# Two graph layers on 8 cores: degree chain by columns, first residual and last degree moved forward, last products by halves, own slab finished last but one

## The chip, the cores and the metric

The kernel runs on the 8 cores of one Trainium2 chip, each with the same program and its own rotation of the inputs. The metric is the device time of the slowest core in microseconds (us); lower is better. In the texts PE is the matrix engine (TensorE), ACT is ScalarE, DVE is VectorE, POOL is GpSimd and SP is SyncE, whose queue issues most transfers.

## What is computed

```python
def reference(x, adj, L0_gnn_weight, L0_gnn_bias, L1_gnn_W, L1_gnn_B):   # x 4096x128, adj 4096x4096, symmetric support
    a = adj + eye(4096);  d = rsqrt(sum(a, axis=1))
    h = maximum(layernorm(x), 0)
    x = x + d[:, None] * a * d[None, :] @ (h @ L0_gnn_weight) + L0_gnn_bias
    h = maximum(layernorm(x), 0)
    weights = where(adj < 1, exp(-(1 / adj - 1) ** 2 / 0.5), 0)
    return x + weights @ (h @ L1_gnn_W + L1_gnn_B)
```

All is float32. Each core returns 512 of the 4096 rows, but its layer 1 needs the layer-0 result of all rows, so each core computes layer 0 in full, and reads the whole matrix for that.

## The kernel before

**Slabs, steps, cells.** The 4096 nodes are 32 tiles of 128 and 8 slabs of 512. Slab 7 (`OTHER`) holds the core's own rows. The other 28 tiles are worked off in 14 steps of two tiles (`STEPS`, `STEP_T`); a cell is a 256x256 block. `loads` is the list of transfers into slots of `store`, set out by a planner (`place`), and `work` is PE's list of degree sums, cell products and own products. For each step DVE sums the rows of cells, PE turns the sum into a column (`degree_sums`, L532), and ACT makes from it the inverse root of the degree and scales the step's tiles of `support` (`scale_support`, L680 to L706): estimate by Ln and Exp, one Newton step, all written one column at a time, each sub-step waiting for the whole sub-step before it. PE then multiplies the cells (`cell_products`, L550 for 512 columns, L555 for 256) into eight accumulators `bank[j]`. A product of 512 columns shows as two PE records in the profile, one per pass.

**The last degree.** Step 14 is the own slab, with four columns instead of two. Its sum comes from `own_sum` (L526). After it stand one or two more cell products and the last own products (L569, two pieces of four tiles each); the second piece needs the support tiles that this degree scales. DVE adds the own products to `own_acc` (`add_own_products`, L980), and then makes `droot` and `epsdeg`, the diagonal (L1028), and the first residual.

**Finishing.** In `finish(n)` PE completes slab `ORDER[n]`: two last columns of cells (L550), or for the own slab one product with the identity (L593), and then the residual through the identity (L597), which DVE made (`residual`, L942 to L954). Behind `finish(n)` PE runs `spread_out(n-1)` (L611, variance), `project1(n-2)` (L620) and `layer1(n-3)` (L630), and after the own slab `turn_own` (L605), which waits for ACT's copy of the finished own slab to `mixed_own` (`copy_own`, L736). ACT runs `norm_parts(n)` (L745, L746), `norm_seed(n-1)` (L751, L753) and `edge_stages`; DVE runs `residual(n+1)`, `edge_stages`, `var_out(n-1)` (L961), `give_message(n-2)` (L969) and `refine_rstd(n-1)`.

**Edges.** The weights of layer 1 are computed in place in the matrix's own rows, two tiles (a group) at a time: DVE masks (L907), ACT inverts (`invert_edges`, four instructions, L717 to L722), DVE divides (L913), ACT weighs (`weigh`, L726). `EDGE_TILES` says how many tiles begin at which time; times 15 to 22 are the finishing stages n = 0 to 7. At n = 5 ACT has two groups to invert and one to weigh, nine instructions of 1024 columns in a row.

**The end.** The last slab's layer-1 products are four of 512 columns into `bank[0]`; DVE adds the own rows of x (L1045) and one transfer stores the result (L475).

```python
ORDER = [0, 1, 2, 3, 4, OTHER, 5, 6]
for stage, lag in ((spread_out, 1), (project1, PROJECT_LAG), (layer1, LAYER1_LAG)):   # PE, behind finish(n)
```

Of the kernel before, what the change touches and what calls it, by code (L numbers as in the profile page):

```python
# [22 lines left out]
P = 128  # L23
# [25 lines left out]
LOAD_SEMS = 16  # L49
DEG_BANK = OTHER  # L50
# [22 lines left out]
DEGREE_AT = [2, 5, 4, 4, 5, 5, 6, 6, 6, 3, 4, 3, 2, 1]  # L73
# [6 lines left out]
ORDER = [0, 1, 2, 3, 4, OTHER, 5, 6]  # L80
# [41 lines left out]
def order_of_products():  # L122
# [3 lines left out]
    for s in range(STEPS):  # L126
        for j in range(OTHER):
            if j == (DEGREE_AT[s] if s + 1 < STEPS else OTHER - 1):
                work.append(("degree", s + 1))
# [166 lines left out]
def graph_layers():  # L296
# [22 lines left out]
    with ExitStack() as ctx:  # L319
# [3 lines left out]
        def sem(name):  # L323
# [51 lines left out]
        summed, row_added, row_folded, col_added, degree_out, dlog_ready, dseed_ready, newton, scale_ready, support_ready = map(  # L375
            sem, ("summed", "row_added", "row_folded", "col_added", "degree_out", "dlog_ready", "dseed_ready", "newton", "scale_ready", "support_ready"))
# [64 lines left out]
        def _(sp):  # L441
# [32 lines left out]
            sp.wait_ge(result_ready, 1)  # L474
            sp.dma_start(out_d, result).then_inc(stored, 16)  # L475
            sp.wait_ge(stored, 16)

        @block.tensor
        def _(pe):
# [144 lines left out]
            def layer1(n):  # L624
                j = LAYER1_ORDER[n]
                pe.wait_ge(message_ready, PLACE[j] + 1)
                for t in range(SLAB_T):
                    k = j * SLAB_T + t
                    pe.wait_ge(weighed, k // EDGE_T + 1)
                    last = pe.matmul(bank[0][:, :], message[:, k, :], own[:, k, :], start=n == 0 and t == 0,  # L630
                                     stop=n == SLABS - 1 and t == SLAB_T - 1)
                if n == SLABS - 1:
                    last.then_inc(layer1_done, 1)
# [22 lines left out]
            for n in range(SLABS - 3, SLABS):  # L656
                layer1(n)

        @block.scalar
        def _(act):  # L660
# [14 lines left out]
            def scale_support(step):  # L675
# [12 lines left out]
                act.activation(dhalf[:, tiles], dseed[:, tiles], ACT.Copy, scale=-0.5)  # L688
                for k in columns:
                    last = act.activation(dprod[:, k], dseed[:, k], ACT.Copy, scale=degree[:, k])  # L690
                last.then_inc(newton, 1)
                act.wait_ge(newton, 3 * step + 1)
# [6 lines left out]
                last.then_inc(newton, 1)  # L699
                act.wait_ge(newton, 3 * step + 3)  # L700
                for k in columns:
                    last = act.activation(scale[:, k], dinv[:, k], ACT.Copy, scale=rstd0[:, k])
                last.then_inc(scale_ready, 1)
                act.wait_ge(scale_ready, step + 1)
                for k in range(tiles.start, tiles.stop):
                    last = act.activation(support[:, k, :], support[:, k, :], ACT.Copy, scale=scale[:, k:k + 1])  # L706
# [104 lines left out]
        def _(dve):  # L811
# [123 lines left out]

            def residual(n):

                j, tokens = ORDER[n], xb[n % XB]
                if n == 0:
                    dve.wait_ge(consts_in, 3 * 16)  # L940
                dve.wait_ge(xb_in[n % XB], 16 * (n // XB + 1))
                dve.tensor_tensor(tokens, tokens, bias[0][:, :].unsqueeze(1).to_broadcast([P, SLAB_T, D]), ALU.add).then_inc(biased, 1)  # L942
# [84 lines left out]
            dve.wait_ge(support_ready, STEPS + 1)  # L1027
# [50 lines left out]
```

## Time and profile before

| what | value |
|---|---|
| time, median of 2 runs | 364.68 us (363.56 to 365.79) |
| profiled execution, device time | 361.24 us |
| its span on the slowest core (core 4) | 359.7 us |
| spans of the 8 cores | 355.4 to 359.7 us |
| mean granted PE clock, by core | 0.957 to 0.967 |
| busy on core 4: PE, DVE, ACT | 318.5, 249.8, 153.4 us |

The profiled execution has 1.5 us around its span. In the rows below a time is in us from the span's start, the second number is the length of the row's work, and a bracket at the end of a row gives how long the engine sat idle before it and what ended that.

### The profile page before, as it was taken

To read this page: it belongs to the slowest core of one execution; us is meant where nothing else is said; L and a number is where in the kernel's file an instruction comes from. 1 tells how busy PE (TensorE), PEld (TensorE's weight loads), DVE (VectorE), ACT (ScalarE), POOL (GpSimd) and SP (SyncE) were. 2 spreads that over 40 slices of the span, in tenths; PEclk is the share of its full clock that TensorE was granted. 3 is DMA by queue.
4 is the path that set the end of the run, shared out by engine and by line. 5 is a ranking of instruction groups with operands and counts; after the bars stand their busy time and mean duration, and the time that the engine had idled before them with its cause. 6 is when DMAs were issued, how large, how long until landed. Compare 5 with 4: busy or idle time off the path is not lost.

```text
span 359.7 us, 4664 instructions; the slowest of 8 cores (355.4 to 359.7 us)
## 1 busy us (share of the span) xinstructions
PE 318.5 (89%) x1132; PEld 192.0 (53%) x1132; DVE 249.8 (69%) x430; ACT 153.4 (43%) x352; POOL 2.8 (1%) x20
## 2 busy tenths in 40 slices
PE   5994693894989699999999999999998899899996
PEld 2883341453546455546464756667663565566662
DVE  0289847858686877838988989878703986983440
ACT  3242230030312033030318918998748639749500
POOL 3000000000000000000000000000000000000000
PEclk9998598796999899999999999999999999899999
DMA  8999999999999999999997937446999110100000
GB/s 152 310 331 343 326 341 321 332 336 331 331 273 347 304 290 321 277 287 301 322 326 177 307 121 231 138 154 209 295 325 313 51 39 29 32 0 1 2 0 30
DMA packets 20522, 80.52 MB, mean 224 GB/s; under 512 B 2192, under 2 KB 2704, under 8 KB 14864
## 3 DMA queue, kind: packets, MB, share of 16 engines
q1 hardware_dynamic: 19488, 79.18, 68.7%
q10 hardware_dynamic: 1008, 1.05, 1.4%
q8 instruction: 10, 0.16, 0.2%
q14 instruction: 16, 0.13, 0.2%
HBM read 79.95 MB, written 0.26 MB: 223 GB/s over the span
## 4 chain that ended last, share of the span: by engine, by line
PE 42%; DMA 32%; DVE 13%; issue 5%; ACT 4%; SPq 3%; DVEq 1%; ACTq 0%
DMA store<-adj_cells 32%; PE bank L550 14%; PE bank L555 11%; PE bank L630 7%; PE bank L569 4%; DVE row_part L851 3%; PE bank L620 2%; DVE store L907 2%; DVE row_part L861 1%; DVE store L946 1%; SPq L465 1%; PE bank L611 1%; SPq L443 1%; DVE store L942 1%; PE bank L597 1%
## 5 line engine op out<-in xcount | busy, mean ns | idle before, releaser
L550 PE MATMUL bank<-store,support 128*128 128x512 f32 x300 | 140.0, 606 | 10.6 <-DMA store<-adj_cells 8.9
L550 PEld LDWEIGHTS bank<-store,support 128*128 128x128 f32 x300 | 56.9, 195 | 71.4 <-issue 70.2
L555 PE MATMUL bank<-store,support 128*128 128x256 f32 x296 | 74.0, 401 | 13.1 <-DMA store<-adj_cells 8.4
L555 PEld LDWEIGHTS bank<-store,support 128*128 128x128 f32 x296 | 58.9, 201 | 30.8 <-issue 23.4
L851 DVE TENSOR_TENSOR row_part<-row_part,store 128x1024 f32<-128x1024 f32 x40 | 49.0, 1225 | 17.1 <-DMA store<-adj_cells 14.3
L680 ACT ACTIVATE degree<-bank 128x2 f32<-128x2 f32 (+1 forms) x15 | 2.5, 169 | 131.5 <-PE bank L532 126.5
L569 PE MATMUL bank<-store,support 128*128 128x512 f32 x64 | 29.0, 596 | 2.1 <-ACT support L706 1.5
L630 PE MATMUL bank<-store 128*128 128x512 f32 x64 | 30.1, 619 | 0.0
L913 DVE TENSOR_TENSOR store<-store 128x1024 f32<-128x1024 f32 x16 | 19.2, 1221 | 8.3 <-ACT store L722 8.2
L900 DVE TENSOR_TENSOR store<-store 128x256 f32<-128x256 f32 (+3 forms) x28 | 22.0, 787 | 2.9
L929 DVE TENSOR_TENSOR own_sum<-own_sum,store 128x512 f32<-128x512 f32 x30 | 20.7, 691 | 4.6 <-DMA store<-adj_own 2.2
L897 DVE TENSOR_TENSOR store<-store 128x256 f32<-128x256 f32 (+3 forms) x28 | 21.9, 781 | 1.0 <-DMA store<-adj_cells 1.0
L569 PEld LDWEIGHTS bank<-store,support 128*128 128x128 f32 x64 | 11.9, 190 | 17.0 <-issue 16.9
L630 PEld LDWEIGHTS bank<-store 128*128 128x128 f32 x64 | 12.4, 202 | 13.4 <-issue 13.4
L907 DVE SCALAR_TENSOR_TENSOR store<-store 128x1024 f32<-128x1024 f32 x16 | 19.0, 1220 | 0.0
L720 ACT ACTIVATE store<-store,tiny 128x1024 f32<-128x1024 f32 x16 | 18.2, 1136 | 0.0
L717 ACT ACTIVATE store<-store 128x1024 f32<-128x1024 f32 x16 | 16.8, 1048 | 2.5 <-issue 2.5
L722 ACT ACTIVATE store<-store 128x1024 f32<-128x1024 f32 x16 | 16.9, 1058 | 1.5
L718 ACT ACTIVATE store<-store 128x1024 f32<-128x1024 f32 x16 | 16.7, 1044 | 0.0
L726 ACT ACTIVATE store<-store 128x1024 f32<-128x1024 f32 x16 | 16.1, 1042 | 0.0
L844 DVE TENSOR_TENSOR row_part<-store 128x1024 f32<-128x1024 f32 x9 | 11.0, 1223 | 6.9 <-DMA store<-adj_cells 6.9
L861 DVE TENSOR_TENSOR row_part<-row_part,store 128x512 f32<-128x512 f32 x20 | 13.8, 692 | 2.0
(94 smaller groups left out, 288.1 us busy)
## 6 DMA issues: line engine op xcount, KB each, us to landing
store<-adj_cells SPq DMA_DIRECT2D x38, 1024.0 KB, 14.9
store<-adj_cells SPq DMA_DIRECT2D x46, 256.0 KB, 9.8
store<-adj_own SPq DMA_DIRECT2D x8, 1024.0 KB, 7.2
store<-adj_cells SPq DMA_DIRECT2D x10, 768.0 KB, 12.6
store<-adj_cells SPq DMA_DIRECT2D x14, 512.0 KB, 10.6
store<-x_turned SPq DMA_DIRECT2D x8, 256.0 KB, 7.6
store<-x_tiles SPq DMA_DIRECT2D x5, 256.0 KB, 2.6
store<-x_tiles ACTq DMA_DIRECT2D x3, 256.0 KB, 11.6
```

The costliest lines, as they stand in the source:

```text
L550: last = pe.matmul(bank[j][:, :].rearrange("p (h w) -> p h w", w=W), support[:, k, 0:D], cut, start=first, stop=False, skip_group_check=True)
L555: last = pe.matmul(bank[j][:, half], support[:, k, 0:D], store[:, slot, a, :], start=first and n == 0, stop=False, skip_group_check=True)
L569: last = pe.matmul(bank[OTHER][:, :], support[:, k, 1:D + 1], own[:, k, :], start=k == pieces[0] * PIECE_K, stop=k == (pieces[-1] + 1) * P ...
L630: last = pe.matmul(bank[0][:, :], message[:, k, :], own[:, k, :], start=n == 0 and t == 0, stop=n == SLABS - 1 and t == SLAB_T - 1)
L720: act.activation(t, t, ACT.Ln, bias=tiny[:, :]).then_inc(edge_log, 1)
L851: add = dve.tensor_tensor(pair, pair, c[:, at:at + 2], ALU.add)
L861: add = dve.tensor_tensor(half[0], half[0], c[:, at], ALU.add)
L897: dve.tensor_tensor(out, out, c[:, :, 0, :], ALU.add).then_inc(col_added, 1)
L900: dve.tensor_tensor(out, out, c[:, :, 1, :], ALU.add).then_inc(summed, 1)
L907: dve.scalar_tensor_tensor(edge_tiles(q), edge_tiles(q), 1.0, edge_tiles(q), ALU.is_lt, ALU.mult).then_inc(masked, 1)
L913: dve.tensor_tensor(edge_tiles(q), edge_tiles(q), recip[q % RECIPS], ALU.mult).then_inc(divided, 1)
L929: dve.tensor_tensor(own_sum[:, :], own_sum[:, :], own[:, k, :], ALU.add).then_inc(own_summed, 1)
```

## The change

It has five parts. The degree chain on ACT waits column by column instead of sub-step by sub-step. The last degree sum stands one cell product earlier in PE's list (`DEGREE_AT`). On DVE the first residual (its bias add now a function of its own, `add_bias`) stands ahead of the last own add and the diagonal. The own slab is finished in place 6 instead of 5 (`ORDER`). The last slab's products are written as two halves of 256 columns into two banks, each with its own DVE add and its own store. The planner's loads and slots are the same before and after.

```diff
-DEGREE_AT = [2, 5, 4, 4, 5, 5, 6, 6, 6, 3, 4, 3, 2, 1]
+DEGREE_AT = [2, 5, 4, 4, 5, 5, 6, 6, 6, 3, 4, 3, 2, 5]
-ORDER = [0, 1, 2, 3, 4, OTHER, 5, 6]
+ORDER = [0, 1, 2, 3, 4, 5, OTHER, 6]
-            if j == (DEGREE_AT[s] if s + 1 < STEPS else OTHER - 1):
+            if j == DEGREE_AT[s]:
...
-            sp.wait_ge(result_ready, 1)
-            sp.dma_start(out_d, result).then_inc(stored, 16)
-            sp.wait_ge(stored, 16)
+            for n, half in enumerate(HALVES):
+                sp.wait_ge(result_ready, n + 1)
+                sp.dma_start(out_d[:, half], result[:, half]).then_inc(stored, 16)
+            sp.wait_ge(stored, 2 * 16)
...
+            def last_products():
+                j = LAYER1_ORDER[SLABS - 1]
+                pe.wait_ge(message_ready, PLACE[j] + 1)
+                pe.wait_ge(weighed, ((j + 1) * SLAB_T - 1) // EDGE_T + 1)
+                for half, place_of in zip(HALVES, (bank[0], bank[3])):
+                    for t in range(SLAB_T):
+                        k = j * SLAB_T + t
+                        last = pe.matmul(place_of[:, half], message[:, k, :], own[:, k, half], start=place_of is bank[3] and t == 0,
+                                         stop=t == SLAB_T - 1, skip_group_check=True)
                     last.then_inc(layer1_done, 1)
...
                 for k in columns:
-                    last = act.activation(dstep[:, k], dprod[:, k], ACT.Identity, scale=dhalf[:, k], bias=threehalves[:, :])
-                last.then_inc(newton, 1)
-                act.wait_ge(newton, 3 * step + 2)
+                    act.wait_ge(multiplied_up, k.stop)
+                    act.activation(dstep[:, k], dprod[:, k], ACT.Identity, scale=dhalf[:, k], bias=threehalves[:, :]).then_inc(stepped, 1)
                 for k in columns:
-                    last = act.activation(dinv[:, k], dstep[:, k], ACT.Copy, scale=dseed[:, k])
-                last.then_inc(newton, 1)
-                act.wait_ge(newton, 3 * step + 3)
+                    act.wait_ge(stepped, k.stop)
+                    act.activation(dinv[:, k], dstep[:, k], ACT.Copy, scale=dseed[:, k]).then_inc(inverse_ready, 1)
...
-            for s in own_steps:
-                if s >= STEPS:
-                    add_own_products(s)
-            dve.wait_ge(scale_ready, STEPS + 1)
+            add_bias(0)
+            dve.wait_ge(inverse_ready, TILES)
             dve.tensor_tensor(droot[:, :], degree[:, :], dinv[:, :], ALU.mult).then_inc(eps_ready, 1)
             dve.tensor_scalar(epsdeg[:, :], degree[:, :], EPS, None, ALU.mult).then_inc(eps_ready, 1)
             dve.wait_ge(eps_ready, 2)
             dve.wait_ge(support_ready, STEPS + 1)
+            residual(0)
+            for s in own_steps:
+                if s >= STEPS:
+                    add_own_products(s)
...
-            dve.tensor_tensor(result, bank[0][:, :], x1_own, ALU.add).then_inc(result_ready, 1)
+            dve.tensor_tensor(result[:, first], bank[0][:, first], x1_own[:, first], ALU.add).then_inc(result_ready, 1)
+            dve.tensor_tensor(x1_own[:, second], bank[0][:, second], x1_own[:, second], ALU.add).then_inc(x1_ready, 1)
+            dve.wait_ge(x1_ready, 2)
+            dve.wait_ge(layer1_done, 2)
+            dve.tensor_tensor(result[:, second], bank[3][:, second], x1_own[:, second], ALU.add).then_inc(result_ready, 1)
```

PE around the last degree sum, before. `bank7` is the own slab's accumulator, `own_sum` the sum behind the last degree.

```order
L550 MATMUL bank3<-store,support 128x512 x2
L555 MATMUL bank4<-store,support 128x256 x4
L550 MATMUL bank5<-store,support 128x512 x2
L526 MATMUL bank7<-ones,own_sum 128x1 x4
L555 MATMUL bank6<-store,support 128x256 x4
L569 MATMUL bank7<-store,support 128x512 x8
L550 MATMUL bank0<-store,support 128x512 x4
```

The same place after:

```order
L554 MATMUL bank3<-store,support 128x512 x2
L559 MATMUL bank4<-store,support 128x256 x4
L530 MATMUL bank7<-ones,own_sum 128x1 x4
L554 MATMUL bank5<-store,support 128x512 x2
L559 MATMUL bank6<-store,support 128x256 x4
L573 MATMUL bank7<-store,support 128x512 x8
L554 MATMUL bank0<-store,support 128x512 x4
```

The degree sum has moved ahead of the product into `bank5`; two cell products now stand between it and the own products.

ACT from the norm parts of slab 4 (`bank4`) to the copy of the own slab (`own_sum<-bank7`), before:

```order
L745 ACTIVATE store<-bank4 128x512
L746 ACTIVATE store<-bank4 128x512
L751 ACTIVATE vlog<-var 128x4
L753 ACTIVATE vseed<-vlog 128x4
L726 ACTIVATE store<-store 128x1024 x2
L736 ACTIVATE own_sum<-bank7 128x512
```

The same stretch after:

```order
L729 ACTIVATE store<-store 128x1024
L730 ACTIVATE store<-store 128x1024
L732 ACTIVATE store<-store,tiny 128x1024
L734 ACTIVATE store<-store 128x1024
L729 ACTIVATE store<-store 128x1024
L730 ACTIVATE store<-store 128x1024
L732 ACTIVATE store<-store,tiny 128x1024
L734 ACTIVATE store<-store 128x1024
L738 ACTIVATE store<-store 128x1024
L748 ACTIVATE own_sum<-bank7 128x512
```

The copy of the own slab stood before the nine edge instructions of n = 5, and now stands right behind them.

DVE at the end of the degree chain, before:

```order
L980 TENSOR_TENSOR own_acc<-own_acc,bank7 128x512
L1024 TENSOR_TENSOR droot<-degree,dinv 128x32
L1025 TENSOR_SCALAR epsdeg<-degree 128x32
L1028 TENSOR_TENSOR row_part<-ident,dinv 128x512
L942 TENSOR_TENSOR store<-store,bias0 128x512
L946 SCALAR_TENSOR_TENSOR store,token_sum<-store,droot,support 128x128 x4
```

The same place after:

```order
L954 TENSOR_TENSOR store<-store,bias0 128x512
L1040 TENSOR_TENSOR droot<-degree,dinv 128x32
L1041 TENSOR_SCALAR epsdeg<-degree 128x32
L964 SCALAR_TENSOR_TENSOR store,token_sum<-store,droot,support 128x128 x4
L968 TENSOR_SCALAR token_mean<-token_sum 128x4
L972 TENSOR_TENSOR store<-store,token_mean 128x512
L998 TENSOR_TENSOR own_acc<-own_acc,bank7 128x512
L1048 TENSOR_TENSOR row_part<-ident,dinv 128x512
```

The add that waits for the last own products, and the diagonal, have moved behind the whole first residual.

## Rows read from the trace of the kernel before

**Rows 1.** Spans and mean granted PE clock of the two longest cores

```profile
core 2: 359.5 us, clock 0.962
core 4: 359.7 us, clock 0.957
```

**Rows 2.** Timeline of PE on core 4, from the last degree on: start, length

```profile
263.98 0.95 PE L526 MATMUL bank<-ones,own_sum 128*128 128x1 f32 x8
...
266.60 3.60 PE L569 MATMUL bank<-store,support 128*128 128x512 f32 x8
271.71 3.67 PE L569 MATMUL bank<-store,support 128*128 128x512 f32 x8 [1.51 <-ACT support L706]
...
280.42 1.13 PE L597 MATMUL bank<-ident,store 128*128 128x128 f32 x8 [1.60 <-DVE store L954]
281.39 3.60 PE L550 MATMUL bank<-store,support 128*128 128x512 f32 x8
284.82 1.05 PE L597 MATMUL bank<-ident,store 128*128 128x128 f32 x8
```

**Rows 3.** Timeline of ACT on core 4, the last degree chain

```profile
266.98 1.22 ACT L694 ACTIVATE dstep<-dprod,threehalves,dhalf 128x1 f32<-128x1 f32 x4 [0.37 <-ACT dprod L690]
...
270.18 1.28 ACT L706 ACTIVATE support<-support,scale 128x129 f32<-128x129 f32 x4
```

**Rows 4.** Timeline of DVE on core 4, own add, residuals, first divide and a variance

```profile
275.56 0.69 DVE L980 TENSOR_TENSOR own_acc<-own_acc,bank 128x512 f32<-128x512 f32 x1 [15.65 <-PE bank L569]
...
280.19 0.69 DVE L942 TENSOR_TENSOR store<-store,bias 128x512 f32<-128x512 f32 x1
...
287.39 1.22 DVE L913 TENSOR_TENSOR store<-store 128x1024 f32<-128x1024 f32 x1
...
320.58 0.15 DVE L961 TENSOR_TENSOR var<-bank,epsdeg 128x4 f32<-128x4 f32 x1
```

**Rows 5.** Timeline of ACT on core 4 while slabs are finished

```profile
285.75 1.06 ACT L722 ACTIVATE store<-store 128x1024 f32<-128x1024 f32 x1
...
306.98 0.59 ACT L746 ACTIVATE store<-bank 128x512 f32<-128x512 f32 x1
...
318.15 0.58 ACT L736 ACTIVATE own_sum<-bank 128x512 f32<-128x512 f32 x1
...
323.81 1.06 ACT L717 ACTIVATE store<-store 128x1024 f32<-128x1024 f32 x1
...
331.99 1.04 ACT L726 ACTIVATE store<-store 128x1024 f32<-128x1024 f32 x1
```

**Rows 6.** Timeline of PE on core 2, from the variance of slab 3 on

```profile
308.66 1.02 PE L611 MATMUL bank<-share,store 128*128 128x1 f32 x8 [0.94 <-ACT store L746]
...
316.85 1.13 PE L620 MATMUL bank<-weight,store 128*128 128x128 f32 x8 [0.20 <-DVE var L961]
...
321.50 1.02 PE L605 MATMUL bank<-own_sum,from_rest_centred 128*128 128x512 f32 x2
...
331.90 3.60 PE L550 MATMUL bank<-store,support 128*128 128x512 f32 x8
```

**Rows 7.** Timeline of DVE on core 4, the last add

```profile
356.59 0.69 DVE L1045 TENSOR_TENSOR own_acc<-bank,row_part 128x512 f32<-128x512 f32 x1 [7.72 <-PE bank L630]
```

**Rows 8.** Timeline of SP on core 2, the store

```profile
357.18 0.35 SPq L475 DMA_DIRECT2D out_turned<-own_acc  x1
```

**Rows 9.** Issues by line on core 2: median us from issue to landing last

```profile
out_turned<-own_acc SPq DMA_DIRECT2D x1, 256.0 KB, 2.1
```

**Rows 10.** Timeline of DVE on core 4, a tensor of 256 columns

```profile
215.23 0.42 DVE L897 TENSOR_TENSOR store<-store 128x256 f32<-128x256 f32 x1
```

**Rows 11.** Timeline of PE on core 4, the products of its slow stretch

```profile
309.66 5.20 PE L630 MATMUL bank<-store 128*128 128x512 f32 x8
```

**Rows 12.** Windows of core 4: busy, count per engine, granted clock, DMA share, GB/s

```profile
310.00:312.00 2.00, 2.00 (x3) 0.68 (x3) 1.79 (x11) 1.91 (x3) 0.00 (x0) 0.50 0.00 0
```

**Rows 13.** PE's wait for a degree chain in the middle of core 4's span

```profile
130.08 1.96 PE L550 MATMUL bank<-store,support 128*128 128x512 f32 x4 [0.59 <-ACT support L706]
```

More of the change, by code:

```diff
@@ L49 @@
 LOAD_SEMS = 16
+HALVES = (slice(0, OWN // 2), slice(OWN // 2, OWN))
 DEG_BANK = OTHER
@@ L374, in graph_layers @@
             sem, ("var0_ready", "log0_ready", "seed0_ready", "newton0"))
-        summed, row_added, row_folded, col_added, degree_out, dlog_ready, dseed_ready, newton, scale_ready, support_ready = map(
-            sem, ("summed", "row_added", "row_folded", "col_added", "degree_out", "dlog_ready", "dseed_ready", "newton", "scale_ready", "support_ready"))
+        summed, row_added, row_folded, col_added, degree_out, dlog_ready, dseed_ready, scale_ready, support_ready = map(
+            sem, ("summed", "row_added", "row_folded", "col_added", "degree_out", "dlog_ready", "dseed_ready", "scale_ready", "support_ready"))
+        halved, multiplied_up, stepped, inverse_ready = map(
+            sem, ("halved", "multiplied_up", "stepped", "inverse_ready"))
         own_summed, multiplied, own_multiplied, own_out = map(sem, ("own_summed", "multiplied", "own_multiplied", "own_out"))
@@ L629, in layer1 @@
                     pe.wait_ge(weighed, k // EDGE_T + 1)
-                    last = pe.matmul(bank[0][:, :], message[:, k, :], own[:, k, :], start=n == 0 and t == 0,
-                                     stop=n == SLABS - 1 and t == SLAB_T - 1)
-                if n == SLABS - 1:
+                    pe.matmul(bank[0][:, :], message[:, k, :], own[:, k, :], start=n == 0 and t == 0, stop=False,
+                              skip_group_check=True)
+            def last_products():
[7 more added lines that the diff above has]
+                                         stop=t == SLAB_T - 1, skip_group_check=True)
                     last.then_inc(layer1_done, 1)
@@ L655, in _ @@
             project1(SLABS - 1)
-            for n in range(SLABS - 3, SLABS):
+            for n in range(SLABS - 3, SLABS - 1):
                 layer1(n)
+            last_products()
         @block.scalar
@@ L934, in refine_rstd, with add_bias @@
                 refine(newton1, 4 * n, vseed[:, tiles], var[:, tiles], vtmp[:, tiles], rstd1[:, tiles])
-            def residual(n):
-                j, tokens = ORDER[n], xb[n % XB]
+            def add_bias(n):
                 if n == 0:
@@ L941, in residual @@
                 dve.wait_ge(xb_in[n % XB], 16 * (n // XB + 1))
+                tokens = xb[n % XB]
                 dve.tensor_tensor(tokens, tokens, bias[0][:, :].unsqueeze(1).to_broadcast([P, SLAB_T, D]), ALU.add).then_inc(biased, 1)
+            def residual(n):
+                j, tokens = ORDER[n], xb[n % XB]
+                if n:
+                    add_bias(n)
                 dve.wait_ge(biased, n + 1)
@@ L1032, in _ @@
                 for stage, lag in LAGS:
-                    if 0 <= n - lag < SLABS:
+                    if 0 <= n - lag < SLABS and (stage != residual or n - lag):
                         stage(n - lag)
@@ L1043, in _ @@
             dve.wait_ge(x1_ready, 1)
+            first, second = HALVES
             dve.wait_ge(layer1_done, 1)
-            dve.tensor_tensor(result, bank[0][:, :], x1_own, ALU.add).then_inc(result_ready, 1)
+            dve.tensor_tensor(result[:, first], bank[0][:, first], x1_own[:, first], ALU.add).then_inc(result_ready, 1)
[3 more added lines that the diff above has]
+            dve.tensor_tensor(result[:, second], bank[3][:, second], x1_own[:, second], ALU.add).then_inc(result_ready, 1)
     return nc
```

13 lines of the change are left out of this document (6 added, 7 removed).

## The prediction

> **What bounds the kernel now.** I read the spans of the cores first [rows 1]: core 4 (359.7) and core 2 (359.5) decide the metric. The chain of waits and the timeline of PE then say that in the last two fifths of the span PE is the bound: its products follow one another without a gap except at three places on every core. They are 1.51 us before the second group of own products, ended by ACT's scaled support; 1.60 us before the first residual product, ended by DVE [rows 2]; and 0.94 to 0.95 us before the variance of slab 3, ended by ACT's norm parts [rows 6]. Core 2 waits another 0.20 us for a variance on DVE [rows 6]. Core 4 has no such wait but loses as much and more elsewhere: its products at 309.66 take 5.20 us, where the same eight take 3.60 [rows 2, 11], and the granted clock stands at 0.50 of full speed there, which is 1.2 GHz [rows 12]. So a saving is worth its full size only if it stands before or at one of these waits, and only until the next engine is late. I make the sum on core 2, since core 4's slow stretch need not come back.
>
> **The degree earlier, and its chain by columns.** The degree sum moves ahead of one product of four records, half of the 3.43 us that eight take (281.39 to 284.82) [rows 2]: 1.72 us earlier. In the chain for four columns the seams between sub-steps are 0.37 us ahead of L694, and between its end (268.20) and the start of L706 (270.18) two more sub-steps of 0.85 us stand, which leaves 0.28 for three seams [rows 3]. With a wait for each column none of these has to be a drain: 0.65 us. The support of the own slab was ready at 270.18 + 1.28 = 271.46 and will be at 269.1. No instruction is added, but a dozen waits that are already met are. No short ACT instruction with such a wait stands in the trace; from zero, as between long instructions, to the 0.09 us of a seam for each of 12, that is 0 to 1.1 us. I take zero, since the wait only repeats what the engine's own order gives, and keep both ends.
>
> PE can start the second own group when the first ends. A group shows 3.60 us but the next starts after 3.43, so the overlap is 0.17: the group starts at 266.60 + 3.43 = 270.03 instead of 271.71, a gain of 1.68, and saves another 0.07 that a group after a wait is longer (3.67 against 3.60). With 0.25 us of signal (support ended at 271.46, PE began at 271.71 [rows 2, 3]) the support is there at 269.35, so 0.7 us of PE's work covers ACT's chain.
>
> In the 13 earlier steps with two columns the same seams save some 0.3 us of a wait such as the 0.59 at 130.08 [rows 13]. The transfers bound that part, and PE waits for them again behind it. I count zero; the bounds are 0 and the 0.59 of that row. A loss of the same size is the other bound, should the waits cost.
>
> **The first residual.** It needs the support (269.1) and no longer the own products: some 2.3 us later, at 271.5, it is done, and PE asks for it at 270.03 + 2 x 3.43 = 276.89 instead of 280.42. The wait of 1.60 goes, with its overlap of 0.17 and 0.08 of restart (1.13 against 1.05). What stands behind it on DVE, the own add, waits for PE until 273.6 anyway. Together PE is 1.68 + 0.07 + 1.77 + 0.08 = **3.60 us** earlier from 281.39 on [rows 2].
>
> **Who is late next: ACT and DVE.** DVE reaches the second residual at about 275.0 (own products' end 273.6, own add and diagonal of 0.69 each) instead of 280.19, 5.2 us earlier, so it would be at the divide of 287.39 by 282.2 [rows 4]. But that divide needs ACT's inversion, which ended at 285.75 + 1.06 = 286.81 and hangs on PE's first finished slab [rows 5]: 3.60 earlier is 283.21, and with 0.1 us of signal the divide starts at 283.3. That is **4.09 us** earlier, and this amount is then handed on: variance, seed, residual, inversion follow one another on DVE and ACT without slack up to the norm parts of slab 3 (L746 at 306.98 [rows 5]). PE would be there only 3.60 earlier, so its wait of 0.94 shrinks to about 0.6 and PE restarts 4.09 earlier: on core 2 at 308.66 - 4.09 = 304.57 [rows 6].
>
> **The own slab in place 6.** PE's work from there to `turn_own` was 12.84 us (308.66 to 321.50) [rows 6], of which 0.57 was the short wait for the variance and its restarts. Now a whole further stage, slab 5's, stands in between: from L605 at 321.50 plus its 0.86 to the next slab's L550 at 331.90 is 9.54 us [rows 6]. PE would reach `turn_own` 12.27 + 9.54 = 21.81 us after its restart. It waits there for ACT's copy of the own slab. Before, that copy ran at 318.15, ahead of the nine edge instructions from 323.81 to 331.99 + 1.04; now it stands behind them [rows 5]. These start 0.66 us after the variance of slab 4, DVE at 320.58 [rows 4], with the two seed instructions between: at 321.24 on the old time scale. Nine instructions and their seams take 323.81 to 332.94, 9.13 us; the copy takes 0.58 [rows 5] and the signal to PE 0.25. So PE could go on at 331.20. PE's restart on the same scale was 306.98 + 0.73 = 307.71 (norm part, then signal). The copy frees PE 23.5 us after the restart, PE is there after 21.8: a **new wait of about 1.7 us**. The extra slab in return covers the 0.57 of the variance. Behind it PE has its old work: 0.88 for `turn_own`, then 331.90 to 357.18, 25.28 us, to the store's issue [rows 6, 8]. Core 2: 304.57 + 23.5 + 0.88 + 25.28 = 354.2 instead of 357.18, **-2.95**.
>
> **The end by halves.** Eight products of 256 columns pass as many columns as four of 512; I take it that PE neither gains nor loses. The last add covers 256 columns, 0.42 instead of 0.69 us [rows 7, 10]: -0.27. The other half's add and store lie beside 1.72 us of PE. The store took 2.1 us for 256 KB [rows 9]; half the bytes cost between 1.05 and 2.1. I take 1.9, a gain of 0.2, close to the one row there is, and keep both ends.
>
> The Trainium skill, "DMA: Bandwidth & Descriptors", section "Anatomy of one DMA — SWDGE (gpsimd) path", puts a fixed part of about 2.0 us on each transfer, mostly the receipt of the last byte. By that rule the halved store gains next to nothing, about 0.1 us, and the sum would be 0.1 us poorer. The trace's 2.1 us for the whole store agrees with it.
>
> Sum on core 2: -2.95 - 0.27 - 0.2 = **-3.4 us**. Core 4 also drops its slow stretch and ends earlier still, so core 2 becomes the slowest, at 356.1. The profiled execution's 361.24 becomes 361.24 - 3.6 = 357.6, 1% less. The median shown, 364.68, lies 3.4 us above that execution, by the scatter of runs; on its scale I predict **361.2 us**.
>
> **Rivals.** (a) *No new wait.* If the edge instructions are done in time, all waits on core 2 go: 3.60 + 1.1 + 0.57 + 0.47 = -5.7, so 359.0. Against it: the chain on ACT and DVE would have to move by 5.8 us, and the divide's wait for ACT caps it at 4.1. It remains possible where I have a seam too long. (b) *The column waits cost what a seam costs.* Then support is ready at 270.2 instead of 269.1, PE still waits 0.4 before the second own products, with the restart's 0.07, and everything behind comes that much later: -2.9 in place of -3.4, and with losses of up to 0.59 in the earlier steps 361.8 to 362.4. The change then doesn't do in part what it says. For it: the chain is made of instructions so short that a seam of 0.09 is nearly half of one. Against it: the column waited for is always several instructions old.
>
> (c) *Slower: the slow clock behind the waits.* Core 4 shows the mechanism and its price: behind a wait of PE ended by ACT the clock falls to 1.2 GHz, and eight products take 5.20 - 3.60 = 1.6 us more [rows 2, 11, 12]. After the change two waits are left, 0.6 us before the variance of slab 3 and 1.7 at `turn_own`, and the small products of the last slabs follow. One such stretch on the slowest core leaves -1.8, two leave -0.2. It decides at 3.4 us of slow clock: with a third stretch the sum is -3.4 + 4.8 = +1.4, so 366.1. For it: the wait at `turn_own` is new, and longer than the 0.95 on core 4. Against it: waits of 1.51 and 1.60 brought no such stretch [rows 2], and core 2 had none behind its 0.94 [rows 6].
>
> The Trainium skill, "TensorE: Matmul & The Clock Gate", section "What's actually happening", says that an idle PE falls to 1.2 GHz and returns to 2.4 GHz once busy again. By that rule the new wait of 1.7 us itself brings rival (c)'s 1.6 us, and the sum would be -1.8; the trace shows both outcomes behind waits of this size.
>
> **How the numbers follow.** The forecast has 0.5, (a) 0.15, (b) 0.2, (c) 0.1, half of that for one stretch's 362.8, half for more, and the rest 0.05. The bounds of the unknown costs (0.59 both ways upstream, 1.1 for the waits, 1.05 for the store) and one slow stretch lead from 358.0 to 365.0, which leaves out most of (c) and the best of (a). A measurement here tells about 2%, 7.3 us, from no change. None of the cases reaches that: faster 0.04, within 0.93, slower 0.03, for what no row shows.
>
> **What would show it.** In the profile after: no wait before the second own products and none before the first residual product; the variance of slab 3 with about 0.6 us of wait; a new wait of 1.7 us at `turn_own`, released by ACT's copy, and nine edge instructions right before that copy; slabs 4 and 5 without a wait for a variance; a last add of 0.42 us. Wrong would make it an ACT chain of the last degree that is no shorter than before, a `turn_own` without a wait, or a core that loses time ahead of 198 us.

## The result and the profile after

| | before | changed |
|---|---|---|
| time, median (runs) | 362.37 us (25) | 358.20 us (26) |
| lowest to highest | 360.67 to 365.79 | 356.62 to 361.71 |
| ratio, 95% interval | | 0.990 [0.988, 0.992] |

The changed kernel is 1.0% faster. That is inside the 2% which the prediction called no change, but the interval stays clear of 1. The time forecast was 361.2 us; 2.3 us of the distance of 3.0 is that the two runs shown first (364.68) lay that much above the median of 25. As a ratio the forecast was 361.2 / 364.68 = 0.990. A second sample, in which the kernel before had a median of 357.46 us, gave 0.995 (below), so the size of the gain is less sure than this interval says.

The profiled execution (360.37 us) is among the slowest of the 26. Its page gives this head and, further down, the spans of all cores:

```profile
span 358.8 us, 4766 instructions; the slowest of 8 cores (350.6 to 358.8 us)
```

```profile
core 2: 357.7 us, clock 0.957
...
core 7: 358.8 us, clock 0.962
```

Core 2, on which the sum was made, fell from 359.5 [rows 1] to 357.7 only. To see why, I cut every span at the start of the last own products. The work on PE's list up to that point is the same in all versions, whatever place the last degree has. Core 2 before, the start of these products in the timeline of PE, then its last add in that of DVE:

```profile
267.58 2.74 PE L569 MATMUL bank<-store,support 128*128 128x512 f32 x6
```

```profile
356.42 0.69 DVE L1045 TENSOR_TENSOR own_acc<-bank,row_part 128x512 f32<-128x512 f32 x1 [7.72 <-PE bank L630]
```

The timeline of PE on core 2 after the change, from the last degree to the last products, with every wait in it:

```profile
264.97 0.95 PE L530 MATMUL bank<-ones,own_sum 128*128 128x1 f32 x8
269.31 7.03 PE L573 MATMUL bank<-store,support 128*128 128x512 f32 x16
...
306.33 1.02 PE L615 MATMUL bank<-share,store 128*128 128x1 f32 x8 [0.46 <-ACT store L758]
...
329.80 1.10 PE L609 MATMUL bank<-own_sum,from_rest_centred 128*128 128x512 f32 x2 [1.49 <-ACT own_sum L748]
...
351.54 3.62 PE L645 MATMUL bank<-store 128*128 128x256 f32 x16
```

These answer to [rows 2, 6]. The 16 own products are one row of 7.03 us, so the 1.51 us for the support is gone, and no row has a wait for the first residual, once 1.60. The variance of slab 3 still waits 0.46 (once 0.94), the short wait before L624 (once L620) is gone, and `turn_own` (L609) waits 1.49 us for ACT's copy. That copy in the timeline of ACT on the same core, with the first and last of the edge instructions ahead of it, answers to [rows 5]:

```profile
319.95 1.06 ACT L729 ACTIVATE store<-store 128x1024 f32<-128x1024 f32 x1
...
328.13 1.04 ACT L738 ACTIVATE store<-store 128x1024 f32<-128x1024 f32 x1
329.08 0.58 ACT L748 ACTIVATE own_sum<-bank 128x512 f32<-128x512 f32 x1
```

The last degree chain on ACT, same core, answers to [rows 3]; the brackets ahead of the sub-steps are gone:

```profile
266.02 0.17 ACT L695 ACTIVATE degree<-bank 128x4 f32<-128x4 f32 x1 [5.51 <-PE bank L530]
...
266.75 0.84 ACT L705 ACTIVATE dprod<-dseed,degree 128x1 f32<-128x1 f32 x4
267.50 1.21 ACT L709 ACTIVATE dstep<-dprod,threehalves,dhalf 128x1 f32<-128x1 f32 x4
268.61 0.84 ACT L712 ACTIVATE dinv<-dstep,dseed 128x1 f32<-128x1 f32 x4
269.35 0.84 ACT L715 ACTIVATE scale<-dinv,rstd 128x1 f32<-128x1 f32 x4
270.09 1.27 ACT L718 ACTIVATE support<-support,scale 128x129 f32<-128x129 f32 x4
```

And the end on DVE, then the list of DMA issues (the last number is us from issue to landing), which answer to [rows 7, 9]:

```profile
353.54 0.42 DVE L1066 TENSOR_TENSOR own_acc<-bank,row_part 128x256 f32<-128x256 f32 x1 [6.01 <-PE bank L645]
355.26 0.42 DVE L1070 TENSOR_TENSOR own_acc<-bank,row_part 128x256 f32<-128x256 f32 x1 [0.91 <-PE bank L645]
```

```profile
out_turned<-own_acc SPq DMA_DIRECT2D x2, 128.0 KB, 1.9
```

From the start of the own products to the end of the last add, core 2 took 89.53 us before (267.58 to 357.11) and takes 86.37 after (269.31 to 355.68). I call this stretch the **back**. From there to the end of the span is the **tail**: 2.39 before, 2.02 after. So behind the cut core 2 is 3.5 us faster. Ahead of the cut it is 1.7 us slower (269.31 against 267.58), and that is where half of this core's gain went.

### The profile page after: what moved, and what is told of

It reads as the page before. It is cut to its first block, busy times and chain, and to the rows that moved or that the text cites. A ratio compares the mean times of both kernels' runs of the same rounds, so it can differ in the third digit from the quotient of the medians.

```text
span 358.8 us, 4766 instructions; the slowest of 8 cores (350.6 to 358.8 us)
## 1 busy us (share of the span) xinstructions
PE 318.7 (89%) x1140; PEld 193.3 (54%) x1140; DVE 250.4 (70%) x432; ACT 148.0 (41%) x352; POOL 2.8 (1%) x20
## 3 DMA queue, kind: packets, MB, share of 16 engines
q10 hardware_dynamic: 1008, 1.05, 1.0%
## 4 chain that ended last, share of the span: by engine, by line
PE 44%; DMA 25%; DVE 14%; issue 8%; ACT 6%; SPq 1%; DVEq 1%; ACTq 0%
DMA store<-adj_cells 24%; PE bank L554 16%; PE bank L559 12%; PE bank L573 5%; DVE row_part L863 4%; PE bank L634 3%; DVE store L919 2%; PE bank L491 2%; ACT store L732 2%; ACT store L729 2%; DVE row_part L873 2%; PE bank L506 1%; PE bank L499 1%; DMA store<-x_turned 1%; PE bank L645 1%
## 5 line engine op out<-in xcount | busy, mean ns | idle before, releaser
L554 PE MATMUL bank<-store,support 128*128 128x512 f32 x300 | 142.6, 617 | 12.1 <-DMA store<-adj_cells 12.0
L573 PE MATMUL bank<-store,support 128*128 128x512 f32 x64 | 28.7, 593 | 1.1 <-DMA store<-adj_own 1.1
L634 PE MATMUL bank<-store 128*128 128x512 f32 x56 | 25.0, 592 | 0.0
L634 PEld LDWEIGHTS bank<-store 128*128 128x128 f32 x56 | 10.2, 190 | 10.5 <-issue 10.5
L491 PE MATMUL bank<-store,centre 128*128 128x512 f32 x16 | 10.8, 777 | 5.1 <-DMA store<-x_turned 5.1
```

Of the source, the lines that this page charges most:

```text
L554: last = pe.matmul(bank[j][:, :].rearrange("p (h w) -> p h w", w=W), support[:, k, 0:D], cut, start=first, stop=False, skip_group_check=True)
L573: last = pe.matmul(bank[OTHER][:, :], support[:, k, 1:D + 1], own[:, k, :], start=k == pieces[0] * PIECE_K, stop=k == (pieces[-1] + 1) * P ...
```

## The experiments

The back is the same on all eight cores of a kernel, to 0.1 us (but for the kernel before on cores 4 and 6 and e4 on core 7, which have 1.15 us more, with a slow clock behind the variance of slab 3), so it separates effects of a tenth of a microsecond that the ratio can't. The table holds both. "Cut" is the mean over cores of the start of the own products in the one profiled execution; each ratio is against the kernel before, in the same series on the same chip. Runs e1, e2, e3 and e7 shared one chip, e0, e4, e6 and e8 a second, the other four a third. The kernel before was profiled in none of these three series, so compare a cut only with those of the same chip; e2 has the old code ahead of it.

| kernel | ratio, 95% interval | back, us | cut, us |
|---|---|---|---|
| before | 1 | 89.53 | 265.0 |
| changed | 0.990 [0.988, 0.992] | 86.4 | 265.8 |
| e0_changed, the same | 0.995 [0.992, 0.998] | 86.4 | 262.2 |
| e1_old_order | 0.989 [0.986, 0.992] | 85.2 | 261.6 |
| e2_order_only | 1.004 [1.001, 1.007] | 90.7 | 262.1 |
| e3_whole_chain | 0.992 [0.990, 0.994] | 86.5 | 261.5 |
| e4_old_residual | 0.999 [0.996, 1.001] | 88.7 | 261.8 |
| e5_whole_end | 0.991 [0.987, 0.994] | 86.6 | 261.6 |
| e6_old_degree | 0.992 [0.989, 0.995] | 87.1 | 261.9 |
| e7_degree10_later | 0.988 [0.985, 0.991] | 86.4 | 261.1 |
| e8_order_and_degree10 | 0.985 [0.982, 0.988] | 85.2 | 260.6 |
| e8_again | 0.982 [0.978, 0.985] | 85.2 | 261.0 |
| e9_edges_later | 0.979 [0.975, 0.983] | 84.0 | 260.5 |
| e11_new_order_edges | 0.987 [0.983, 0.991] | 85.9 | 261.7 |

**Is the order of slabs a gain or a loss?** First the changed kernel with the old order, then the kernel before with the new one.

```diff
-ORDER = [0, 1, 2, 3, 4, 5, OTHER, 6]
+ORDER = [0, 1, 2, 3, 4, OTHER, 5, 6]
```

> The changed kernel with the own slab back in place 5; all other parts stay. Theory A (the order costs what the prediction says: PE waits 1.5 us at turn_own for ACT's copy, behind nine edge instructions, and the extra slab in front hides only the 0.2 us wait for a variance and its restarts): no wait at turn_own, the wait of 0.2 us for the variance of slab 3 back, 1.1 us faster than the changed kernel, so a ratio to the kernel before of 0.987 where the changed kernel has 0.990. Theory B (the new place pays for itself elsewhere, by a shorter chain on ACT or DVE): the ratio is 0.990 or above.

```diff
-ORDER = [0, 1, 2, 3, 4, OTHER, 5, 6]
+ORDER = [0, 1, 2, 3, 4, 5, OTHER, 6]
```

> The kernel before with nothing changed but the own slab's place, 6 instead of 5. Theory A: the same price without the other parts, 1.1 us slower than the kernel before, ratio 1.003, with a new wait of 1.5 to 1.8 us at turn_own on every core. Theory B: ratio 1.000 or below.

The new order costs 1.17 us of the back either way: 86.39 against 85.22, and 90.70 against 89.53. Alone it makes the kernel before 0.4% slower, an interval above 1. All four waits of e2 in the timeline of PE on core 0:

```profile
265.19 3.67 PE L569 MATMUL bank<-store,support 128*128 128x512 f32 x8 [1.52 <-ACT support L706]
...
273.91 1.13 PE L597 MATMUL bank<-ident,store 128*128 128x128 f32 x8 [1.61 <-DVE store L954]
...
301.19 1.02 PE L611 MATMUL bank<-share,store 128*128 128x1 f32 x8 [0.94 <-ACT store L746]
...
324.66 1.10 PE L605 MATMUL bank<-own_sum,from_rest_centred 128*128 128x512 f32 x2 [1.50 <-ACT own_sum L736]
```

The new wait at `turn_own` comes with the order and with nothing else, and it takes the place of the 0.20 before L620.

**What are the other parts worth, each taken out alone?** The chain in whole sub-steps again (one wait for the last column in place of one for each; the same for the three later sub-steps):

```diff
+                act.wait_ge(multiplied_up, columns[-1].stop)
                 for k in columns:
-                    act.wait_ge(multiplied_up, k.stop)
```

> The changed kernel with the degree chain back to whole sub-steps (each sub-step of ACT waits for all columns of the one before), all else as changed. The last chain ends about 0.7 us later, at which PE still has work for 0.6 us more, so nothing moves at the end of the kernel. Theory A (the columns gain nothing where the transfers bound the time; they take PE's three waits of 0.6 us for ACT away and hand them to one longer wait for DVE before the degree sum of step 10, 1.6 us, behind which the clock falls on the slowest cores): the wait there is 0.7 to 1.2 us again, no slow stretch behind it, and the time is that of the changed kernel or up to 1 us less, ratio 0.987 to 0.990. Theory B (the columns gain 0.3 us a step ahead of 198 us): 0.3 to 0.6 us slower than the changed kernel, ratio 0.991 to 0.992.

Then the residual behind the own add and the diagonal again:

```diff
-            add_bias(0)
+            for s in own_steps:
+                if s >= STEPS:
+                    add_own_products(s)
...
-            residual(0)
-            for s in own_steps:
-                if s >= STEPS:
-                    add_own_products(s)
...
+            add_bias(0)
+            residual(0)
```

> The changed kernel with the first residual back behind the last own add and the diagonal. Theory A (the residual's place is worth more than the wait of 1.6 us in front of it, since DVE and not ACT then hands on the delay: the chain of DVE and ACT moves by 1.75 us instead of 4.1 to 4.25): a wait of about 1.6 us before the first residual product, 2.4 us slower than the changed kernel, ratio 0.996 to 0.997. Theory B (only the wait itself comes back, because ACT is the later one anyway): 1.8 us slower, ratio 0.995.

The end in one piece again (and with it one group of products of 512 columns and one store):

```diff
-HALVES = (slice(0, OWN // 2), slice(OWN // 2, OWN))
+HALVES = (slice(0, OWN),)
```

> The changed kernel with the end of before: one product group of 512 columns, one add, one store, all else changed. Theory (halves save 0.27 us in the add and 0.35 in the store, as 2.07 us from the last add to the end of the span against 2.42 before says): about 0.6 us slower than the changed kernel, with a last add of 0.69 us and some 2.4 us from its end to the end of the span. Rival (the 0.35 is scatter of the store): the distance from the last add to the end of the span is the same 2.1 us as with halves, and only 0.27 us is lost. The difference in the ratio, 0.001 to 0.002, is too small for the interval, so the rows decide.

And the last degree in its old place:

```diff
-DEGREE_AT = [2, 5, 4, 4, 5, 5, 6, 6, 6, 3, 4, 3, 2, 5]
+DEGREE_AT = [2, 5, 4, 4, 5, 5, 6, 6, 6, 3, 4, 3, 2, 6]
```

> The changed kernel with the last degree sum back behind one cell product more; the chain by columns stays. Theory A (the columns alone take 0.75 us off the chain and leave a wait of 0.6 us before the second own products, which is handed on to the end): 0.7 us slower than the changed kernel, ratio 0.992. Theory B (columns alone suffice to hide the chain): no wait, and the ratio of the changed kernel. Theory C (columns bring nothing): a wait of 1.5 us there, ratio 0.994.

The residual is the large one. Without its move the back is 2.32 us longer (88.71), and two old waits are there again, as the timeline of PE on core 0 of e4 shows with all its waits:

```profile
274.50 1.13 PE L601 MATMUL bank<-ident,store 128*128 128x128 f32 x8 [1.60 <-DVE store L972]
...
301.77 1.02 PE L615 MATMUL bank<-share,store 128*128 128x1 f32 x8 [0.94 <-ACT store L758]
...
325.25 1.10 PE L609 MATMUL bank<-own_sum,from_rest_centred 128*128 128x512 f32 x2 [1.50 <-ACT own_sum L748]
```

The ratio points the same way: e4 has 0.999 where the changed kernel has 0.995 on the same chip, some 1.3 us, and both intervals are wide enough for 2.3.

The old place of the degree brings 0.42 us of the wait for the support back and costs 0.66 of the back:

```profile
266.73 3.67 PE L573 MATMUL bank<-store,support 128*128 128x512 f32 x8 [0.42 <-ACT support L718]
```

The chain by columns is worth 0.07 us of the back and no more, though it does shorten ACT's work. These are its first and last rows on core 0 of e3, with whole sub-steps:

```profile
259.52 0.17 ACT L695 ACTIVATE degree<-bank 128x4 f32<-128x4 f32 x1 [3.18 <-PE bank L530]
...
264.40 1.28 ACT L718 ACTIVATE support<-support,scale 128x129 f32<-128x129 f32 x4
```

From the first start to the last end it takes 6.16 us, against 5.34 by columns (266.02 to 271.36 above). With the degree one product earlier, PE's own work covers either.

The end in one piece has a back 0.25 us longer and a tail of 2.40 to 2.74 us over its cores, median 2.50; the changed kernel has 2.00 to 2.11, median 2.06, and the kernel before 2.39 to 2.73. So the shorter tail is not scatter, and the halves save 0.25 + 0.4 us. The ratio can't tell this, as was expected.

These four single parts add up to 0.07 + 0.66 + 2.32 + 0.25 = 3.3 us of the back. Together they bring 90.70 - 86.39 = 4.3. The rest of 1.0 us is mostly shared: chain and degree shorten the same wait of 1.5 us, and either alone covers most of it (all of it in e3, all but 0.42 in e6). No run took both out.

**Is the new wait at `turn_own` only the queue on ACT?** The edge tiles of time 19 begin one time later, so that the copy stands ahead of them:

```diff
-EDGE_TILES = {8: 4, 9: 2, 10: 6, 11: 4, 12: 2, 13: 2, 14: 2, 16: 4, 17: 2, 19: 4}
+EDGE_TILES = {8: 4, 9: 2, 10: 6, 11: 4, 12: 2, 13: 2, 14: 2, 16: 4, 17: 2, 20: 4}
```

> The changed kernel, own slab last but one, with the four edge tiles of time 19 begun at time 20, so that ACT's copy of the own slab no longer stands behind nine edge instructions. Theory (the new wait of 1.5 us at the turn of the own slab is only that queue on ACT): the wait vanishes, the wait of 0.5 before the variance stays, and the kernel is 1.5 us faster than the changed one and about as fast as with the old order, a ratio near 0.986 to 0.990. Rival (the edge weights are needed soon after): the products of layer 1 wait for weights instead, for 1 us or more, and nothing is gained.

The wait at `turn_own` is gone, so its cause is shown. But the back gains 0.54 us, not 1.5: eight edge instructions now stand ahead of the norm parts of the last slab, and PE waits there. Both waits of core 0:

```profile
298.66 1.02 PE L615 MATMUL bank<-share,store 128*128 128x1 f32 x8 [0.46 <-ACT store L758]
...
332.00 1.02 PE L615 MATMUL bank<-share,store 128*128 128x1 f32 x8 [0.96 <-ACT store L758]
```

The theory had the wait right and the gain wrong; the rival's wait came, but for norm parts and not for weights.

**Ahead of the cut.** The 0.59 us waits for a degree chain [rows 13] are gone after the change and come back with whole sub-steps (e3 has three again on core 2, 1.8 us in all). In the changed kernel PE is then early at another place: the degree sum of step 10 waits for DVE, which has the own add of the step before ahead of it. Core 2 of the kernel before, timeline of PE:

```profile
199.42 0.58 PE L532 MATMUL bank<-ones,row_sum 128*128 128x1 f32 x4 [1.23 <-DVE own_acc L980]
199.86 3.70 PE L555 MATMUL bank<-store,support 128*128 128x256 f32 x16
```

The same core of the changed kernel:

```profile
199.46 0.58 PE L536 MATMUL bank<-ones,row_sum 128*128 128x1 f32 x4 [1.71 <-DVE own_acc L998]
199.90 5.39 PE L559 MATMUL bank<-store,support 128*128 128x256 f32 x16
```

The sum starts at the same time in both, since DVE sets it: the 0.5 us by which PE comes earlier only makes the wait longer. The 1.7 us that core 2 lost ahead of the cut are the 16 products behind it, 5.39 us instead of 3.70. Core 4 of e6 has a longer wait at the same place, and the same 16 take 3.70:

```profile
194.96 0.58 PE L536 MATMUL bank<-ones,row_sum 128*128 128x1 f32 x4 [1.89 <-DVE own_acc L998]
195.40 3.70 PE L559 MATMUL bank<-store,support 128*128 128x256 f32 x16
```

The windows of core 2 of the changed kernel and of core 4 of e6 give the clock (the number behind the POOL column, 1.00 being 2.4 GHz) as 0.83, a mean over slow and fast parts, and 1.00:

```profile
198.00:208.00 10.00, 8.54 (x30) 6.53 (x31) 9.48 (x14) 8.74 (x20) 0.00 (x0) 0.83 0.90 292
```

```profile
195.00:200.00 5.00, 5.00 (x23) 4.09 (x24) 4.48 (x9) 4.82 (x17) 0.00 (x0) 1.00 0.95 324
```

Cores 2, 4 and 7, the three with the longest spans in that profile, all had it: 1.6 to 1.7 us of wait, and 5.39 - 3.70 = 1.7 us of slow clock. It isn't all that differs ahead of the cut: at the start of this sum the eight cores stood between 2.4 us earlier and 3.4 us later than in the kernel before, core 7 2.0 us later, and one execution of each doesn't say why. The clock can have a part in it: from 60 to 130 us every core of the kernel before has a mean clock of 0.88 to 0.93, from 130 to 198 us every one 1.00. Over the profiles of all kernels: with the column waits in every step and step 10's degree where the change leaves it (seven profiles, 56 cores) the wait goes up to 1.89 us, and seven cores have the slow products behind it, in five executions; in each of the five it is on the core with the longest span (in e6 on one of two with 352.4). With whole sub-steps (before, e2, e3) the longest wait is 1.38 us, and no core is slow there. To take the wait away, step 10's degree goes one cell product later:

```diff
-DEGREE_AT = [2, 5, 4, 4, 5, 5, 6, 6, 6, 3, 4, 3, 2, 5]
+DEGREE_AT = [2, 5, 4, 4, 5, 5, 6, 6, 6, 4, 4, 3, 2, 5]
```

> The changed kernel with one number more changed: the degree sum of step 10 stands one cell product (1.72 us) later in PE's list; transfers and slots are the same. Theory A (PE's wait of 1.6 us before this sum is a pure loss, since PE is the bound from there on, and it brings the slow clock, 5.39 instead of 3.70 us for the next 16 records on three cores): no wait before this sum, no slow stretch behind it, and 1.5 us faster than the changed kernel on a core without and 3 us on a core with the slow stretch, ratio 0.982 to 0.986. Theory B (what follows is bound by transfers or by the own slab's sum, so PE waits later instead): the wait turns up before the last degree sum or in a cell product, and the ratio stays at 0.990.

Then the same with the old order, and the changed kernel as it is beside it:

> The changed kernel with the own slab back in place 5 and the degree sum of step 10 one product later. Theory A (both are losses at different places and add): 1.1 us for the place, and 0.7 to 1.6 us for the wait before that sum, 2 to 2.7 us faster than the changed kernel, ratio 0.982 to 0.985. Theory B (PE's gain ahead of 198 us or so is taken back by a later wait for DVE): 1.1 us faster, ratio 0.987.

> The changed kernel as it is, on the same chip as the three below, so that these can be set against it. Ratio to the kernel before 0.990, with the waits of PE as seen: 0.5 us before the variance of slab 3, 1.5 us at turn_own.

The wait at this place is gone but for 0.3 us on one core of e8; what is left stands at the next degree sum, some 16 us later, on three cores of e7 (0.5 to 1.0 us), two of e8 (0.6 and 1.15) and, of the two kernels below, five of e8_again and three of e9 (0.5 to 1.1), with no slow products behind it. The gain of e7 is less than expected: 0.988. It lies only 0.001 below e1, but e7 has the order that costs 1.17 us (0.0033), so the moved degree is worth about 0.004, 1.5 us, with an interval of over 1 us on each side. On the second chip e8 is 0.010 below e0, 3.6 us, of which the order is 1.2. That makes 1.5 to 2.4 us for the degree, both from single kernels with five to twelve executions.

**A version that beats both.** The third chip had e8 once more, and the same with edge groups later:

> The same kernel as e8_order_and_degree10 once more (changed kernel with the old order of slabs and the degree of step 10 one cell product later), as the yardstick on this chip for the two that move edge groups. If its lead is real, the ratio is again 0.982 to 0.988, with no wait at the turn of the own slab, 0.5 us before the variance of slab 3, 0.2 before one product with the weights, and at most two cores that wait for DVE before the degree of step 10. If it was the luck of one chip, the ratio is like that of the changed kernel, about 0.99.

The kernel that ran under this name had one difference that the expectation leaves out: in all steps but the last, ACT's chain waited in whole sub-steps, as in e3. Its 0.982 is therefore no plain repeat of e8's 0.985; it suggests that the column waits in the earlier steps aren't needed for the lead.

```diff
-EDGE_TILES = {8: 4, 9: 2, 10: 6, 11: 4, 12: 2, 13: 2, 14: 2, 16: 4, 17: 2, 19: 4}
+EDGE_TILES = {8: 4, 9: 2, 10: 6, 11: 4, 12: 2, 13: 2, 14: 2, 16: 2, 17: 4, 20: 4}
```

> The kernel of e8 with edge groups begun later: one group of two tiles from time 16 to 17, and four tiles from time 19 to 20. Theory (the 0.5 us before the variance of slab 3 and the 0.2 before the product with the weights come from edge instructions that stand ahead of the norm parts on ACT and of the variance on DVE): both waits vanish, and the kernel is 0.7 us faster than e8's, a ratio of about 0.983 if that has 0.985. Rival (the work is only put off): PE waits as much or more later, for the edge weights of the last slabs, and the time is that of e8 or longer by up to 1 us.

Both waits are gone, and the back is 1.27 us shorter than e8's, more than the 0.7 of the waits. On core 0 PE's list runs from these products to the last without a bracket, the last add following them:

```profile
262.71 7.03 PE L573 MATMUL bank<-store,support 128*128 128x512 f32 x16
```

```profile
346.24 0.42 DVE L1070 TENSOR_TENSOR own_acc<-bank,row_part 128x256 f32<-128x256 f32 x1 [0.91 <-PE bank L645]
```

At 0.979 [0.975, 0.983] it has the lowest ratio here, below the changed kernel's 0.990 [0.988, 0.992] and 0.995, which are from other series. On its own chip its lead over e8_again (0.982) is within the intervals, and the rows alone tell the two apart. It was made of the old order, the moved degree of step 10 and the later edges together. I didn't count how the 0.6 us beyond the two waits splits; the restart after a wait is longer too (1.13 against 1.05 us, 3.67 against 3.60), and that is only part of it.

## Why the prediction was right, and where it was not

**The number.** 358.20 us lies 0.2 us above the lower end of the range, 358.0, mostly because the base of 364.68 was high. The ratio of 0.990 was met, and that is in part luck: the sum behind the cut came true, but the zero ahead of it did not, and a second sample gave 0.995.

**The three old waits.** The two at the last degree went, and PE is 3.6 us earlier behind them: on core 2 from the cut to the variance of slab 3 it takes 37.02 us instead of 41.08, which is 4.06, and 0.48 of this is the shorter wait. The prediction had 3.60 and 4.09. Its 0.6 us for the remaining wait was inconsistent with these two numbers, which give 0.94 - 0.49 = 0.45; measured, 0.46. The reason given, that ACT hands the delay on, is in the rows too. The first divide on core 4 stands 16.71 us behind the cut instead of 20.79, 4.08 us earlier, and now waits for ACT (timeline of DVE after; before, see [rows 4]):

```profile
285.00 1.23 DVE L925 TENSOR_TENSOR store<-store 128x1024 f32<-128x1024 f32 x1 [1.02 <-ACT store L734]
```

**The new wait.** PE was to go on 23.5 us after that restart, and did after 23.47 (306.33 to 329.80). The nine instructions take 9.13 us as forecast, and the copy ends them. The wait is 1.49 and not 1.7, because PE got there 0.17 us later than reckoned. e2 shows that the order alone brings it, e11 that the queue on ACT is its cause.

**The chain.** The seams were priced at 0.65 us for four columns; they were 1.1 (6.43 us before, from 265.03 to the 271.46 of [rows 3], 5.34 after). The waits for single columns cost nothing that can be seen: 0.84 us for four instructions before and after. So rival (b) is out, both as a time and as a mechanism. The miss moved no time, since the chain was covered already; its 0.07 us on the back is by far the smallest part.

**The end.** The add came as forecast, 0.42 us. The store's term was mis-sized: 0.2 forecast, 0.4 measured on the median of the cores (issue to landing 2.1 to 1.9, the rest between the add and the issue or behind the landing). The fixed part of 2.0 us from the Trainium skill ("DMA: Bandwidth & Descriptors", "Anatomy of one DMA — SWDGE (gpsimd) path") was read by the prediction as leaving 0.1. That section is about transfers issued by gpsimd, while this store is issued by SP, and it adds the bytes at 436 GB/s: as an estimate from its figures, 2.6 us for 256 KB and 0.3 less for half of it. The trace has 2.1 and 1.9 us from issue to landing, and the measured 0.4 decides.

**The sum.** Behind the cut core 2 was to gain 2.95 + 0.27 + 0.2 = 3.4 us and gained 3.16 + 0.37 = 3.5.

**The step that failed: "I count zero" for the 13 earlier steps.** The prediction bounded this term at 0.59 us either way, by the wait that the columns shorten. In the profile core 2 lost 1.7 us ahead of the cut. PE no longer waited three times for ACT and reached the degree of step 10 0.5 us sooner, but DVE let it go on at 199.46 us, as before at 199.42; so far zero was right. The price came behind that longer wait, as 1.7 us of slow clock, on three cores. For this part the prediction reckoned with transfers and with ACT, and neither with DVE nor with the clock. A core that loses time ahead of 198 us was its sign of being wrong: cores 0 and 7 stood 3.4 and 2.0 us later at this sum, others up to 2.4 us earlier, and the cause of that stays open. In the medians it is not the same in each series. The time fell by 4.2 us in the first comparison, where the sum would have it 3.5, but by 1.25 us on the second chip (357.46 to 356.21). With the same code ahead of the cut, then, this part brought between +0.7 and -2.3 us. That the slow stretch sits there, and on the slowest core, is shown, and with the degree of step 10 moved none of 32 cores has it. That it makes the whole of this spread isn't, as only one execution of each kernel shows its waits. That the column waits bring it, by letting PE reach this degree sooner, fits the 1.38 us against the 1.89, but seven slow cores in 56 against none in 24 don't prove it.

**Rivals.** (a), no new wait, didn't come: the divide's bound by ACT held. (c) had the right price and the wrong place: the 1.5 us at `turn_own` brought no slow stretch on any core profiled here, and the slow clock came 100 us earlier, behind a wait ended by DVE. The rule of the Trainium skill ("TensorE: Matmul & The Clock Gate", "What's actually happening"), that an idle PE falls to 1.2 GHz, agrees with core 2, where the clock fell behind 1.71 us of wait. The prediction read it as if such a wait must bring the slow clock, and core 4 of e6, with 1.00 behind 1.89 us, disagrees with that reading.

## What to carry to other kernels

Cut each span at a point up to which the work of the engine that bounds the time is the same in all versions: the stretch behind it compared to 0.1 us here, while the 26 executions of the changed kernel spread over 5 us. A producer moved ahead is worth only the wait it ends, so of several edits that aim at one wait look for the one that the others make superfluous (here the chain by columns). A reordering that moves a small copy behind a block of long instructions makes a wait of its own: move the block with it, and then look at what comes behind the block next.

## What the hardware showed that was not expected

- Waits of the same length did and did not bring the slow clock, even at one place in the program. Before the degree of step 10 the seven that did were 1.53 to 1.78 us; four of 1.57, 1.76, 1.87 and 1.89 us did not, nor did any up to 1.43. At `turn_own` 63 waits of 1.5 to 1.6 us never did; before the variance of slab 3 about 0.95 us did on three of 24 cores. Length alone doesn't decide it, and the runs don't show what does.
- Waiting for single columns on ACT takes 0.2 us off a sub-step of four short instructions: in e3 four start 0.93 to 0.95 us after the four before them, by columns 0.74 us. Each four take 0.84 us in both, so a gap of 0.1 us has become an overlap of 0.1.
- A store in two halves ends the span 2.06 us after the last add, in one piece 2.50 (medians of 8 cores, changed kernel and e5).
